# When the column is transposed and who issues the row vectors: reordering the v stage of a graph layer kernel

## The chip, the cores and the metric

The kernel runs on one core of one Trainium2 chip. The metric is the device time of one execution in microseconds (us), median of several executions. All times below are in us unless marked ns.

## The reference

For each of B = 8 batches, x is 1024 x 512 (N nodes, D features), and the layer computes, in float32:

```python
h = relu(layernorm(x))
z_l, z_g, v = h @ W_lang.T, h @ W_grav.T, h @ W_V.T
A_l = relu(zn @ zn.T) * not_eye            # zn: rows of z_l divided by their norm
A_g = exp(-max(sq_n + sq_m - 2 z_g @ z_g.T, 0) / (2 sigma^2)) * not_eye
K   = w_l * rownorm(A_l * adj) + (1 - w_l) * rownorm(A_g * adj)
out = x + (K @ v) @ W_O.T
```

adj (1024 x 1024) is shared by all batches.

## The kernel before

Every large product is made of float16 halves in three passes (high x high, high x low, low x high), so that TensorE (PE) has most of the work. W_O is folded into W_V once at the start. One batch goes through these stages on PE:

- **diag**: 4 pieces with the diagonal tiles of both Gram matrices (128 short matmuls), in two parts (`diag` and cross). GpSimd splits the cross part into 16-bit planes, SyncE (SP) turns them by a DMA transpose, ScalarE merges the turned planes back (`merge_halves`, L827, one per piece), and GpSimd adds them to the diagonal tiles (L665, `diag_whole`).
- **v**: 8 pieces of 12 matmuls (v = h W). ScalarE evacuates the high half of each piece (`high`, L698), VectorE (DVE) the low half (`low`, L873). Between them, one small PE transpose (`colT`, L1134) turns the column of norms and squares `col` (DVE, L1033 to L1037), ScalarE copies it to SBUF (L766), and it is written to a DRAM scratch (`write_row`, L499) and loaded back broadcast to all 128 partitions as `rows` (`load_rows`, L504, 1 MB in SBUF).
- **off**: 20 pieces of the upper triangle of both Gram matrices, four tiles or fewer each. DVE finishes each piece with `col` and `rows` (`finish`, L1044). The first finish waits for `rows_loaded` and `diag_whole`.
- then the z products of the **next** batch, interleaved with the aggregation K v of this one.

All pieces go through a ring of four PSUM banks: a piece can start when the piece four places ahead of it has been read out. The fifth off piece therefore waits for DVE's first finish.

The normalised rows h of the next batch are made during the v stage, one tile (128 rows) at a time: GpSimd computes mean and scale (`layernorm`), ScalarE normalises (`make_h`, L703) and writes the high half (`high_h`, L712), DVE the low half (`low_h`, L879) and the statistics of the tile two further on, and SP transposes the tile into hT (`transpose_h`, L454) and loads the x tile four further on (`load_xl`, L445). There are two `hn` buffers, so `high_h` of tile i waits until the transpose of tile i - 2 has landed.

The order of all this is written out by hand: `order(last)` gives one sequence of pieces that PE, ScalarE and DVE all follow, `H_AT` says behind which piece an h tile is made, `HALVES_AT` behind which v piece the merges stand, `COLT_AT` ahead of which piece the column is transposed. SP's queue has its own order in `batch`: `load_xl` of four tiles, the four plane transposes, then the h tiles with the row write and load ahead of tile `ROW_WRITE` = 2. In the last batch there are no h tiles; three v pieces stand ahead of the off pieces and five behind, the column is transposed ahead of off piece 0, and SP writes and loads the rows and then issues four loads of adj rows (512 KB each) and six of x tiles (256 KB each) for the end of the kernel.

Of the kernel before, what the change touches and what calls it, by code (L numbers as in the profile page):

```python
# [36 lines left out]
P = 128  # L37
# [13 lines left out]
def gnn_kernel(nc, x, adj, w_lang, w_grav, w_v, w_o, gate_logit, log_sigma, out):  # L51
# [28 lines left out]
    def ends_row(k):  # L80
        return k == OFF - 1 or off_pieces[k + 1][1] != off_pieces[k][1]
# [9 lines left out]
    DG = 2 * T // HB  # L91

    V_LATE = 5
    H_AT = {("v", 3): 0, ("v", 4): 1, ("v", 5): 2, ("v", 6): 3, ("v", 7): 4, ("off", 0): 5, ("off", 2): 6, ("off", 3): 7}
    HALVES_AT = {0: (0, 1), 1: (2, 3)}
    COLT_AT = {False: ("v", 4), True: ("off", 0)}

    def order(last):

# [26 lines left out]
        return [2 * s + 1] if s < T - 1 else [ZT - 1] if s == T else []  # L126


    ROW_WRITE = 2

    MASK_AT = {5: (0, L), 7: (0, G), 9: (1, L), 11: (1, G)}
    MERGE_AT = {6: (L, 1), 8: (G, 1), 14: (L, 2), 16: (G, 2)}
# [12 lines left out]
    with ExitStack() as ctx:  # L145
# [122 lines left out]
        def nth(per_batch, b, i):  # L268

            return b * per_batch + (i + 1)  # L270
# [171 lines left out]
        def _(sp):  # L442
# [48 lines left out]
            for i in range(2):  # L491
                load_xr(0, i)

            def write_row(b):

                if b > 0:
                    sp.wait_ge(rows_loaded, 16 * b)
                sp.wait_ge(colT_ready, nth(1, b, 0))
                sp.dma_start(row_dram.rearrange("m (t p) -> (m t) p", p=P), colT[:, :]).then_inc(row_written, 16)  # L499

            def load_rows(b):

                sp.wait_ge(row_written, 16 * (b + 1))
                sp.dma_start(rows[:, :, :].rearrange("p m n -> p (m n)"),  # L504
                             bass.AP(row_dram.tensor, 0, [[0, P], [1, 2 * N]])).then_inc(rows_loaded, 16)

            def turn_halves(b, k):

                sp.wait_ge(half_split, nth(DG, b, k))
# [2 lines left out]

            def batch(b, last):
                if not last:
                    for i in range(XL):
                        load_xl(b + 1, i)
                for k in range(DG):
                    turn_halves(b, k)
                if last:
                    write_row(b)  # L520
                    load_rows(b)
                    for i in range(2 * AB, T):
                        sp.dma_start(adj_row(b, i)[0], adj[i * P:(i + 1) * P, :]).then_inc(adj_held[i - 2 * AB], 16)
                    for i in range(2, T):
                        sp.dma_start(out_row(b, i), x[b, i * P:(i + 1) * P, :]).then_inc(xr_held[i - 2], 16)
                if not last:
                    for i in range(T):
                        if i == ROW_WRITE:
                            write_row(b)
                            load_rows(b)  # L530
                        transpose_h(b, i)
                        if i + XL < T:

                            load_xl(b + 1, i + XL)
                def transposes(i):

                    for part, split in ((HI, k_hi), (LO, k_split)):
                        sp.wait_ge(split, nth(T, b, i))
                        sp.sem_inc(kt_begun, 1)
                        rowT, landed_, n = kt_at(b, i)  # L540
                        sp.dma_start_transpose(rowT[:, part, :, :], kn_of[i % 2][:, part, :]).then_inc(landed_, 16)

                def next_xr(i):

                    sp.wait_ge(stored[i % 2], 16 * nth(T // 2, b, i // 2))
                    load_xr(b + (i + 2) // T, (i + 2) % T)

                def transpose_planes(i):

                    if i > 1:  # L550
                        sp.wait_ge(merged[G], nth(T - 1, b, i - 2))
                    sp.wait_ge(planes_ready, nth(T - 1, b, i - 1))
                    sp.sem_inc(plane_begun, 1)
                    sp.dma_start_transpose(planeT[:, 0:4 * i * P].rearrange("p (c n) -> p c n", n=P),
                                           plane[:, 0:4 * i * P]).then_inc(plane_landed, 16)

                for i in range(AB, 2 * AB):
                    transpose_planes(i - 1)
                    load_adj(b, i)
                lag = 5 if last else 2  # L560
                for s in range(T + lag):

                    if s < T:
                        transposes(s)
                    if s >= lag and last:
                        store(b, s - lag)
                    if not last and 0 < s < T - 1:
                        load_adj(b, s + 3)
                    if s >= lag and not last:
                        store(b, s - lag)  # L570
                    if s + 3 < (RAW_FROM if last else T):
                        transpose_planes(s + 3)
                    if s >= lag and not last:
                        next_xr(s - lag)
# [9 lines left out]
        def _(pool):  # L584
# [67 lines left out]
            def batch(b, last):  # L652
                for k in range(DG):
                    pool.wait_ge(half_ready, nth(DG, b, k))
                    nc.gpsimd.tensor_copy(by_plane(half_planes(0, k)), diag_words(k)).then_inc(half_split, 1)  # L655
                pool.wait_ge(sq_ready, nth(2, b, 0))
                nc.gpsimd.tensor_tensor(nrm[:, :], sq[:, L, :], half_pos[:, :], ALU.pow).then_inc(nrm_ready, 1)
                if not last:
                    steps[0] = 0
                    for i in range(2):  # L660
                        layernorm(b + 1, i)
                for k in range(DG):
                    pool.wait_ge(sq_ready, nth(2, b, k // 2))
                    pool.wait_ge(half_turned, nth(DG, b, k))
                    nc.gpsimd.tensor_tensor(diag_at(k), diag_at(k), four(half_turned_at(k)), ALU.add).then_inc(diag_whole, 1)  # L665
                if not last:
                    for i in range(2, T):
                        layernorm(b + 1, i)
                if last:
                    for i in range(2 * AB, T):  # L670
                        clear_held(i)
                for m in (L, G):
                    split_planes(b, m, 1)
                for i in range(AB, RAW_FROM if last else T + AB):
                    if i < T:
                        for m in (L, G):
                            split_planes(b, m, i)
                    if not last or i < 2 * AB:
                        clear_diagonal(b, i)
                if last:  # L680
                    for i in range(BY_ACT):
                        if i < 2:
                            pool.wait_ge(xr_loaded[i % 2], 16 * nth(T // 2, b, i // 2))
                        else:
                            pool.wait_ge(xr_held[i - 2], 16)
                        pool.wait_ge(out_scaled, i + 1)
                        nc.gpsimd.tensor_tensor(out_row(b, i), out_row(b, i), scaled_row(i), ALU.add).then_inc(out_summed, 1)
# [7 lines left out]
        def _(act):  # L695
# [61 lines left out]
            def batch(b, last):  # L757
# [5 lines left out]
                for kind, k in order(last)[DG:]:  # L763
# [3 lines left out]
                    if kind == "v":  # L767
                        if last and k == T - V_LATE:
                            exp_row(b, T - 1)
                            high_row(b, last, 1)  # L770
                        high("v", b, k, where["v", k][0])
                        for g in HALVES_AT.get(k, ()):
                            merge_halves(b, g)
                        if not last and k == 1:
                            make_h(b + 1, 0, xl[:, 0, :])
                        if last and k == T - 2:
                            scale_language(b, 2)
                        if last and k == T - 1:
                            high_row(b, last, 2)
                            scale_language(b, 3)  # L780
                        if last:
                            for m, i in LATE_MERGE.get(k, ()):
                                merge_planes(b, m, i)
                    if kind == "h":
                        convert_h(b, k)
                    if kind == "off" and ends_row(k):
                        exp_row(b, off_pieces[k][1])
                    if kind == "off" and k in MERGE_AT:
# [28 lines left out]
            def high_row(b, last, i):  # L817
                act.wait_ge(k_ready, nth(T, b, i))
                if i > 1:
                    rowT, landed_, n = kt_at(B - 1 if last else b, i - 2)  # L820
                    act.wait_ge(landed_, n if last else kt_landed(b, i - 2))
                nc.scalar.activation(kn_of[i % 2][:, HI, :], masked(L, i), ACT.Copy).then_inc(k_hi, 1)

            def merge_halves(b, k):

# [516 lines left out]
```

## Time and profile before

| | us |
|---|---|
| median of 3 runs | 1229.78 |
| lowest and highest | 1227.69, 1234.11 |
| profiled execution, own time | 1233.26 |
| its span, first to last instruction | 1231.4 |
| PE busy | 1211.6 (98%) |
| DVE busy | 854.9 (69%) |
| ScalarE busy | 568.1 (46%) |
| GpSimd busy | 360.8 (29%) |
| DMA queue, share of 16 engines | 63.4% |

The mean granted clock of TensorE is 0.999. The profiled execution's own time is 1.86 us more than its span.

### The profile page before, as it was taken

The page shows a single profiled execution, that of the slowest core. Times are in us where ns is not written, and L with a number is a line of the kernel's source. Part 1 is how long each engine was busy: PE and PEld are TensorE (multiplying, and loading weights), DVE is VectorE, ACT ScalarE, POOL GpSimd, SP SyncE. Part 2 cuts the span into 40 slices and gives each one's busy share as a digit, 9 for nine tenths or more (in the row PEclk, how much of TensorE's full clock was granted, in tenths as well). Part 3 has the DMA queues.
Part 4 walks back from the last instruction along what each step waited for, and adds up shares of the span by engine and source line. Part 5 has one row for each costly group of instructions (what it writes and reads, how often), then busy time and mean ns, then how long its engine had stood idle before and what let it go on. Part 6 is the DMA issues. An engine that isn't in the chain of part 4 may idle for free.

```text
span 1231.4 us, 18750 instructions
## 1 busy us (share of the span) xinstructions
PE 1211.6 (98%) x6943; PEld 625.4 (51%) x6943; DVE 854.9 (69%) x2035; ACT 568.1 (46%) x719; POOL 360.8 (29%) x663
## 2 busy tenths in 40 slices
PE   8999999999999999999999999999999999999998
PEld 4555544555445554545445454454544545445544
DVE  5567876678757777558765687755876468765775
ACT  4354454534535455254462645525455344543443
POOL 3034131532306213052231513234132432313203
PEclk9999999999999999999999999999999999999999
DMA  7026488565867469474696747875488664985554
GB/s 290 1 35 142 108 185 191 139 141 116 200 168 158 113 129 208 140 169 92 144 211 165 152 90 168 192 168 129 97 180 192 140 142 108 189 190 146 161 84 121
DMA packets 376058, 181.39 MB, mean 147 GB/s; under 512 B 340000, under 2 KB 340128, under 8 KB 374944
## 3 DMA queue, kind: packets, MB, share of 16 engines
q1 hardware_dynamic: 375968, 180.21, 63.4%
q8 instruction: 54, 0.88, 0.3%
q14 instruction: 36, 0.29, 0.1%
HBM read 79.69 MB, written 16.84 MB: 78 GB/s over the span
## 4 chain that ended last, share of the span: by engine, by line
PE 77%; DMA 8%; DVE 6%; ACT 4%; SPq 2%; issue 1%; POOL 0%; DVEq 0%; ACTq 0%
PE bank L1147 53%; PE bank L1299 24%; DMA hT<-hn 3%; DMA planeT<-plane 3%; ACT mask_g L827 2%; DMA row_dram<-colT 1%; DVE hn L879 1%; DVE v L873 1%; SPq L445 1%; DMA out_dram<-xr 1%; DMA tri<-in_L_gnn_W_lang_dram 1%; DVE stats L887 1%; SPq L454 1%; ACT v L698 0%; DVE W L904 0%
## 5 line engine op out<-in xcount | busy, mean ns | idle before, releaser
L1147 PE MATMUL bank<-zT 128*128 128x128 f16 (+3 forms) x2944 | 354.1, 282 | 7.5 <-DVE tri L1044 7.5
L1147 PE MATMUL bank<-hT,W 128*128 128x512 f16 x1536 | 341.7, 379 | 0.7 <-issue 0.7
L1147 PEld LDWEIGHTS bank<-zT 128*128 128x128 f16 x2944 | 230.0, 98 | 134.0 <-DVE tri L1044 10.3
L1147 PEld LDWEIGHTS bank<-hT,W 128*128 128x128 f16 x1536 | 150.0, 98 | 179.6 <-issue 1.5
L1299 PE MATMUL bank<-v,KT 128*128 128x512 f16 x1056 | 235.1, 379 | 1.5 <-DVE v L873 1.5
L648 POOL COPY plane<-tri 128x256 uint16<-128x256 uint16 (+3 forms) x190 | 148.5, 817 | 248.7 <-DMA planeT<-plane 234.6
L841 ACT ACTIVATE mask_l<-mask_l,wr 128x1024 f32<-128x1024 f32 x64 | 73.4, 1147 | 232.1 <-DVE wr L990 232.1
L1147 PE MATMUL bank<-W,hT 128*128 128x512 f16 x768 | 168.0, 379 | 0.0
L1299 PEld LDWEIGHTS bank<-v,KT 128*128 128x128 f16 x1056 | 103.2, 98 | 126.2 <-DVE v L873 2.0
L873 DVE TENSOR_TENSOR zT<-bank,zT 128x512 f16<-128x512 f32 x128 | 87.4, 687 | 93.2 <-ACT zT L698 93.2
L995 DVE SCALAR_TENSOR_TENSOR mask_l<-mask_g,wr,mask_l 128x1024 f32<-128x1024 f32 x64 | 85.7, 1338 | 57.5 <-ACT mask_l L841 57.2
L1147 PEld LDWEIGHTS bank<-W,hT 128*128 128x128 f16 x768 | 74.7, 98 | 87.7
L698 ACT ACTIVATE zT<-bank 128x512 f16<-128x512 f32 x128 | 70.3, 582 | 90.6 <-PE bank L1147 90.6
L626 POOL TENSOR_SCALAR_AFFINE_SELECT adjm<-adjm 128x128 f32<-128x128 f32 x60 | 26.5, 442 | 266.2 <-DMA adjm<-in_adj_dram 254.5
L1044 DVE SCALAR_TENSOR_TENSOR tri<-bank,col,rows 128x512 f32<-128x512 f32 (+3 forms) x160 | 90.6, 582 | 15.0 <-PE bank L1147 14.7
L836 ACT ACTIVATE mask_l<-planeT 128x256 uint16<-128x256 uint16 (+6 forms) x53 | 69.6, 1313 | 40.2 <-DMA planeT<-plane 40.2
L850 ACT ACTIVATE tri<-tri,beta 128x1024 f32<-128x1024 f32 (+3 forms) x64 | 49.3, 770 | 79.6 <-DVE tri L1044 79.5
L1299 PE MATMUL bank<-v,rows 128*128 128x512 f16 x360 | 80.1, 379 | 0.0
L655 POOL COPY plane<-tri 128x1024 uint16<-128x1024 uint16 x24 | 25.0, 1043 | 173.9 <-DVE tri L1010 173.9
L1120 DVE SCALAR_TENSOR_TENSOR xr<-bank,vun,xr 128x512 f32<-128x512 f32 x56 | 41.7, 745 | 48.2 <-PE bank L1299 46.1
L879 DVE TENSOR_TENSOR hn<-xl,hn 128x512 f16<-128x512 f32 x56 | 41.2, 736 | 46.2 <-ACT hn L712 46.2
L873 DVE TENSOR_TENSOR v<-bank,v 128x512 f16<-128x512 f32 x64 | 43.1, 682 | 42.7 <-ACT v L698 42.6
(115 smaller groups left out, 1205.3 us busy)
## 6 DMA issues: line engine op xcount, KB each, us to landing
adjm<-in_adj_dram SPq DMA_DIRECT2D x60, 512.0 KB, 3.8
xl<-in_x_dram SPq DMA_DIRECT2D x60, 256.0 KB, 4.0
xr<-in_x_dram SPq DMA_DIRECT2D x58, 256.0 KB, 2.9
out_dram<-xr SPq DMA_DIRECT2D x58, 256.0 KB, 2.4
rows<-row_dram SPq DMA_DIRECT2D x8, 1024.0 KB, 5.5
v<-in_x_dram SPq DMA_DIRECT2D x4, 512.0 KB, 9.5
W<-in_adj_dram SPq DMA_DIRECT2D x4, 512.0 KB, 7.0
planeT<-plane SPq DMA_TRANSPOSE x77, 4.6
```

What stands on the lines that cost most here:

```text
L648: ins = nc.gpsimd.tensor_copy(planes_of(plane, m, i)[:, :, j:j + n, :], words)
L698: nc.scalar.activation(split_target(kind, k, HI), split_source(kind, where), ACT.Copy).then_inc(hi_ready[kind], 1)
L836: nc.scalar.activation(halves(masked(m, i)[:, 0:i * P].bitcast(U16).rearrange("p (j f) -> p j f", j=i)), planes_of(planeT, m, i), ACT.Copy ...
L841: nc.scalar.activation(masked(L, i), masked(L, i), ACT.Copy, scale=wr[:, i % 2, L:L + 1]).then_inc(lscaled, 1)
L850: nc.scalar.activation(t, t, ACT.Exp, scale=beta[:, 0:1]).then_inc(exp_ready, 1)
L873: nc.vector.tensor_tensor(split_target(kind, k, LO), split_source(kind, where), split_target(kind, k, HI), ALU.subtract).then_inc(lo_ready ...
L879: nc.vector.tensor_tensor(hn_part(i, LO), xl[:, i % XL, :], hn_part(i, HI), ALU.subtract).then_inc(lo_ready["h"], 1)
L995: nc.vector.scalar_tensor_tensor(masked(L, i), masked(G, i), wr[:, i % 2, G:G + 1], masked(L, i), ALU.mult, ALU.add).then_inc(k_ready, 1)
L1044: return nc.vector.scalar_tensor_tensor(tri_at(m, i, j, n), src, col[:, m, i:i + 1], rows[:, m, j * P:(j + n) * P], op, op)
L1120: nc.vector.scalar_tensor_tensor(out_row(b, i), product_bank(i, last)[:, :], vun[:, 0:1], out_row(b, i), ALU.mult, ALU.add).then_inc(out_r ...
L1147: last = nc.tensor.matmul(dst, lhs(pl), rhs(pr), start=at == 0, stop=at == n - 1)
L1299: last = nc.tensor.matmul(product_bank(i, last_batch)[:, :], rowT[:, pl, j, :], v[:, pr, j, :], start=at == 0, stop=at == T * len(PASSES) - 1)
```

## The change

In all batches but the last:
- the merges of the turned diagonal planes stand behind v piece 2 (two), 3 and 4, where all four stood behind pieces 0 and 1;
- the h tiles 0 to 4 are made behind v pieces 2 to 6, where it was 3 to 7; tiles 5 to 7 stay behind off pieces 0, 2 and 3;
- the column is transposed ahead of v piece 3, where it was 4;
- ScalarE issues the row write behind v piece 4 and the row load behind v piece 5, where SP did it ahead of h tile 2;
- SP loads two x tiles ahead of the plane transposes and two behind them, where it was four ahead;
- GpSimd makes the scales of tiles 2 and 3 between its additions to the diagonal tiles.

In the last batch the only change is that ScalarE issues the row write and load, at off piece 0, so that SP's four adj and six x loads no longer stand behind them.

```diff
-    H_AT = {("v", 3): 0, ("v", 4): 1, ("v", 5): 2, ("v", 6): 3, ("v", 7): 4, ("off", 0): 5, ("off", 2): 6, ("off", 3): 7}
-    HALVES_AT = {0: (0, 1), 1: (2, 3)}
-    COLT_AT = {False: ("v", 4), True: ("off", 0)}
+    H_AT = {("v", 2): 0, ("v", 3): 1, ("v", 4): 2, ("v", 5): 3, ("v", 6): 4, ("off", 0): 5, ("off", 2): 6, ("off", 3): 7}
+    HALVES_AT = {False: {2: (0, 1), 3: (2,), 4: (3,)}, True: {0: (0, 1), 1: (2, 3)}}
+    COLT_AT = {False: ("v", 3), True: ("off", 0)}
...
-    ROW_WRITE = 2
+    ROW_WRITE, ROW_LOAD = 4, 5
...
             def batch(b, last):
                 if not last:
-                    for i in range(XL):
+                    for i in range(2):
                         load_xl(b + 1, i)
                 for k in range(DG):
                     turn_halves(b, k)
+                if not last:
+                    for i in range(2, XL):
+                        load_xl(b + 1, i)
                 if last:
-                    write_row(b)
-                    load_rows(b)
                     for i in range(2 * AB, T):
                         sp.dma_start(adj_row(b, i)[0], adj[i * P:(i + 1) * P, :]).then_inc(adj_held[i - 2 * AB], 16)
...
                 if not last:
                     for i in range(T):
-                        if i == ROW_WRITE:
-                            write_row(b)
-                            load_rows(b)
                         transpose_h(b, i)
...
                 for k in range(DG):
+                    if not last and k > 1:
+                        layernorm(b + 1, k)
                     pool.wait_ge(sq_ready, nth(2, b, k // 2))
                     pool.wait_ge(half_turned, nth(DG, b, k))
                     nc.gpsimd.tensor_tensor(diag_at(k), diag_at(k), four(half_turned_at(k)), ALU.add).then_inc(diag_whole, 1)
                 if not last:
-                    for i in range(2, T):
+                    for i in range(DG, T):
                         layernorm(b + 1, i)
...
                         high("v", b, k, where["v", k][0])
-                        for g in HALVES_AT.get(k, ()):
+                        if not last and k == ROW_WRITE:
+                            write_row(b)
+                        if not last and k == ROW_LOAD:
+                            load_rows(b)
+                        for g in HALVES_AT[last].get(k, ()):
                             merge_halves(b, g)
...
                     if kind == "h":
                         convert_h(b, k)
+                    if last and (kind, k) == ("off", 0):
+                        write_row(b)
+                        load_rows(b)
...
+            def write_row(b):
+
+                if b > 0:
+                    act.wait_ge(rows_loaded, 16 * b)
+                act.wait_ge(colT_ready, nth(1, b, 0))
+                nc.scalar.dma_start(row_dram.rearrange("m (t p) -> (m t) p", p=P), colT[:, :]).then_inc(row_written, 16)
+
+            def load_rows(b):
+
+                act.wait_ge(row_written, 16 * (b + 1))
+                nc.scalar.dma_start(rows[:, :, :].rearrange("p m n -> p (m n)"),
+                                    bass.AP(row_dram.tensor, 0, [[0, P], [1, 2 * N]])).then_inc(rows_loaded, 16)
```

## Rows read from the trace of the kernel before

**Rows 1.** The page, part 1: busy us of each engine.

```profile
PE 1211.6 (98%) x6943; PEld 625.4 (51%) x6943; DVE 854.9 (69%) x2035; ACT 568.1 (46%) x719; POOL 360.8 (29%) x663
```

**Rows 2.** Waits of PE over the whole span: total, times, longest.

```profile
PE bank L1147 <- DVE tri L1044: 7.5, 6, 2.4
```

**Rows 3.** Timeline of PE (start, duration): diag stage of batches 0, 1, 2, 7.

```profile
72.33 7.31 PE L1147 MATMUL bank<-zT 128*128 128x128 f16 x128
...
220.60 7.31 PE L1147 MATMUL bank<-zT 128*128 128x128 f16 x128
...
367.90 7.31 PE L1147 MATMUL bank<-zT 128*128 128x128 f16 x128
...
1113.68 7.31 PE L1147 MATMUL bank<-zT 128*128 128x128 f16 x128
```

**Rows 4.** Timeline of PE in batch 3: off pieces 0 to 3, and what follows.

```profile
544.86 9.24 PE L1147 MATMUL bank<-zT 128*128 128x512 f16 x48
556.46 5.76 PE L1147 MATMUL bank<-zT 128*128 128x512 f16 x24 [2.36 <-DVE tri L1044]
```

**Rows 5.** Windows of batch 3: stretch, length, busy us, granted clock, DMA.

```profile
558.00:560.00 2.00, 2.00 (x6) 0.76 (x5) 2.00 (x5) 1.01 (x3) 1.76 (x6) 0.50 0.95 126
```

**Rows 6.** Chain that ended last: start, duration, in batches 3 and 5.

```profile
547.18 6.07 DMA hT<-hn
556.46 39.58 PE bank L1147 x240
...
855.13 37.89 PE bank L1147 x240
```

**Rows 7.** Timeline of ScalarE in batch 1: merges, an h tile.

```profile
231.11 2.56 ACT L827 ACTIVATE mask_g<-planeT 128x1024 uint16<-128x1024 uint16 x2
...
238.81 0.62 ACT L712 ACTIVATE hn<-xl 128x512 f16<-128x512 f32 x1
```

**Rows 8.** Timeline of GpSimd in batch 1: the four additions.

```profile
235.55 4.96 POOL L665 TENSOR_TENSOR tri<-tri,mask_g 128x512 f32<-128x512 f32 x4
```

**Rows 9.** Timeline of SP in batch 1: the row load.

```profile
247.65 0.34 SPq L504 DMA_DIRECT2D rows<-row_dram  x1
```

**Rows 10.** Timelines of PE and DVE in batch 0: v stage and column.

```profile
79.48 10.52 PE L1147 MATMUL bank<-W,hT 128*128 128x512 f16 x48
89.91 0.28 PE L1134 MATMUL bank<-ident,col 128*16 128x128 f32 x1
...
89.69 0.17 DVE L1037 TENSOR_SCALAR col<-sq 128x8 f32<-128x8 f32 x1
```

**Rows 11.** Timelines of PE and DVE in batch 1: v stage and column.

```profile
227.75 10.52 PE L1147 MATMUL bank<-W,hT 128*128 128x512 f16 x48
...
234.34 0.22 DVE L1033 TENSOR_SCALAR nrm<-nrm,wun 128x8 f32<-128x8 f32 x1
...
234.98 0.16 DVE L1037 TENSOR_SCALAR col<-sq 128x8 f32<-128x8 f32 x1
```

**Rows 12.** Timelines in the last batch: PE, ScalarE, DVE, SP.

```profile
1128.71 31.60 PE L1147 MATMUL bank<-zT 128*128 128x512 f16 x185
...
1129.88 0.25 ACT L766 ACTIVATE colT<-bank 16x128 f32<-16x128 f32 x1
...
1125.84 1.07 DVE L1033 TENSOR_SCALAR nrm<-nrm,wun 128x8 f32<-128x8 f32 x1
...
1136.80 0.35 DVE L1044 SCALAR_TENSOR_TENSOR tri<-tri,col,rows 128x128 f32<-128x128 f32 x1 [6.08 <-DMA rows<-row_dram]
...
1123.97 1.23 SPq L511 DMA_TRANSPOSE kn<-kn  x1
1130.21 0.34 SPq L499 DMA_DIRECT2D row_dram<-colT  x1
1132.14 0.34 SPq L504 DMA_DIRECT2D rows<-row_dram  x1
```

**Rows 13.** Windows of the last batch: columns as in rows 5, GB/s last.

```profile
1136.00:1140.00 4.00, 4.00 (x23) 1.98 (x21) 3.20 (x7) 0.18 (x1) 0.68 (x2) 1.00 1.00 383
```

More of the change, by code:

```diff
@@ L492, in _ @@
                 load_xr(0, i)
[L494 to L505, printed above, removed]
             def turn_halves(b, k):
```

## The prediction

> **What bounds the kernel now.** I read the page first: PE is busy 98% of the span, the other engines far less [rows 1]. So the time is PE's work plus the gaps in it, and the change alters no PE work; the question is which gaps go and which come. The view of PE's waits names the one large group inside the batches: 7.5 us in 6 waits for DVE's finish of the off pieces, the longest 2.4 [rows 2]. PE's timeline shows where: off pieces 0 to 3 take 9.24 us, then the fifth waits for its bank, 2.36 us in batch 3 [rows 4].
>
> What these gaps cost in full I take from the batch period, the distance between two diag stages. Batch 1 has no gap: 367.90 - 220.60 = 147.30. From batch 0 to the last there are seven periods, 1113.68 - 72.33 = 1041.35, against 7 x 147.30 = 1031.10 [rows 3]. The seven together lose 10.25 us. Of this 7.5 is the waiting and most of the rest is a slower TensorE behind one wait: after the 2.36 us in batch 3 the granted clock was 0.50 in a 2 us stretch, its lower level of 1.2 GHz [rows 5], and the same 240 matmuls took 39.58 us where batch 5 needs 37.89, so 1.69 [rows 6]. Without any of these the profiled execution would have taken 1233.26 - 10.25 = 1223.0. I sum against that own time; it is 3.5 above the median of the runs, whose gaps and clock need not be the same ones, so I take no correction for it and let the range carry it.
>
> **Why the finish is late.** The chain of waits in batch 3 runs through the transpose of h tile 2, issued at 547.18 and landing 6.07 later [rows 6]. ScalarE's high half of h tile 4 needs that buffer; in the hand-written order it stands ahead of the first finish. From landing (553.25) to PE's restart (556.46) it is 3.2 us [rows 4, 6]. The off pieces start 27.98 after the diag stage (below), so batch 3's began at 544.86 - 27.98 = 516.88, and the transpose goes out at +30.3, lands at +36.4, and PE restarts at +39.6 where it wanted to at 27.98 + 9.24 = +37.2.
>
> **Part 1: order of merges, h tiles and column, batches 0 to 6.** All times from the diag stage's start, durations from batch 1. The v stage starts at 227.75 - 220.60 = +7.15 [rows 3, 11]. Its four pieces fill 10.52 with the tail of the last matmul, 10.36 without, so 2.59 each [rows 10]; eight and the column's 0.1 give 7.15 + 20.72 + 0.11 = +27.98. The new order on ScalarE, which gets v piece 2 at +14.9: a merge is 1.2 net (two take 2.4) [rows 7]; a high half about 0.5 net, an h tile about 1.2 (high half and the next normalising). Piece 2: 0.5 + 2.4 + 1.2, to +19.1. Column copy 0.2, piece 3: 0.5 + 1.2 + 1.2, to +22.2. Piece 4: 0.5, the row write, 1.2 and tile 2's high half, +24.7; DVE's half 0.6; the transpose of tile 2 goes out at +25.4, 4.9 us earlier than in batch 3. Even with the same 6.07 to land and the same 3.2 behind it, and 0.5 for v piece 7 that now stands between, the first finish frees the bank at +35.2, against +37.2 wanted. All of the 10.25 goes. A gain beyond it is excluded: no other waits are touched.
>
> What lies beside it: v pieces are read out up to 3 us later than now (piece 4 is on PE until +20.2, read at +22.7), but PE needs a bank only 10.4 us after the piece, so this hides; cover gone, each us costs one. GpSimd's additions (1.25 each, four in 4.96 [rows 8]) now wait for merges that end at +24.2, so the last is done by about +26; two scales in between change nothing before +35. Two x loads stand behind the plane transposes, about +12 to +13; the first of them is wanted by DVE at +19.
>
> **Part 2: ScalarE issues write and load.** No row shows ScalarE issuing a DMA; SP's rows have 0.34 each [rows 12], SP's transposes 1.23 at most [rows 12]. I take 0.34: 0.7 per batch on an engine 46% busy, on slack of about 2 us; at 1.23 each it would be 1.8 more on the chain above, +37.0, still within +37.2. The load goes out at about +25.9 instead of 247.65 - 220.60 = +27.05 [rows 3, 9], so `rows` isn't later. ScalarE reaches it 3 us behind the write, so the wait for the write is mostly gone by then.
>
> **Part 3: the column ahead of v piece 3.** DVE finishes `col` in batch 1 at 235.14, +14.54; PE now wants it at 227.75 + 3 x 2.59 = +14.92: margin 0.38 [rows 11]. In batch 0 DVE is behind with scalars and weights of the start: `col` is ready at 89.86, just as PE arrives, 79.48 + 10.36 = 89.84; its transpose starts at 89.91 [rows 10]. One piece earlier PE arrives at 79.48 + 7.77 = 87.25 and **waits 2.65 us** for 89.91. Nothing in the change moves DVE's work ahead of `col`. Bounds: 2.3 if DVE gains a little, 2.8 with the restart.
>
> **Part 4: the last batch.** Off pieces 0 to 3 start at 1128.71, so piece 4 wants its bank at 1137.95; the first finish starts when the rows land, 1136.80, and ends about 1137.82 [rows 12]. Margin 0.1: each us by which rows come later is a us of PE. Now SP issues four adj and six x loads right behind its last plane transpose, at 1125.20 [rows 12]. That is 4 x 0.52 + 6 x 0.26 = 3.67 MB; the DMA engines moved 383 GB/s in the stretch where such loads ran [rows 13], so they need 9.6 us: to about 1135.4. The row write (1.9 us, 1130.21 to 1132.14) and the row load (4.66 to landing) [rows 12] now run inside that traffic. Ends: no loss at all, if small and early transfers are not held up; if they had to wait until the loads are through, 1135.4 + 1.0 + 4.66, some 4.3 us later. If the two queues share equally, the write loses about 0.5 and the load, started near 1133.3 with 0.8 MB of the others left, moves at half rate for 4 us and loses about 1.5 to 2. I take **2.1**, the sharing: either end would need one queue to have the engines to itself, and no row shows that for two queues.
>
> The Trainium skill (DMA: Bandwidth & Descriptors, Issuing engines are not separate DMA queues) says that transfers started by different engines run on the same 16 DMA engines and interleave, and that another issuer saves only issue time. By that rule the last batch loses about the 2.1, not nothing; the profile here has no second queue to show it.
>
> **Sum.** 1223.0 + 2.65 (column, batch 0) + 0.2 (restart; what a period loses above its wait) + 2.1 (rows, last batch) = 1228.0.
>
> **Rivals.**
> - The clock falls behind the new 2.65 us wait. For it: it is longer than the 2.36 that was followed by the lower clock. Against it: one wait of six was followed so, and the 240 matmuls behind batch 5's wait ran at the full 37.89. Price 1.69 [rows 6]: 1229.7. Chance 0.22.
> - Nothing new is paid: DVE reaches `col` sooner, and rows come in time. Then 1223.0 to 1223.5. For it: bounds above reach zero in part 4; against it: part 3 rests on PE's and DVE's own rows. With only part 4 free it is 1225.9, inside the forecast's range. Chance of 1223.6 or less 0.12.
> - The order does not help: tile 2's transpose and the row load, now on two queues and 0.5 us apart, slow each other so that the transpose takes not 6.07 but 8 or more. From 8.1 on, waits come back. With all of batches 1 to 6 losing what they lose now (9.3): 1228.0 + 9.3 = 1237.3; with half, 1232.7. Chance 0.12, half of it above 1235.9.
> - The other side, slower: the column is late in every batch. The margin is 0.38. DVE's L1033 took 1.07 in the last batch and 0.22 in batch 1 [rows 11, 12]; with two such operations slowed, `col` comes 1.6 later, PE waits 1.2 in each of six batches: 1228.0 + 7.3 = 1235.3. It decides from 1.3 per batch. Against it: GpSimd's additions, which ran beside that slow one, start later in the new order, not earlier. Chance 0.07.
>
> The forecast itself has 0.47, its own range 1226 to 1230.5. A change of 0.5%, 6.1 us, is about what a measurement of this kernel can tell from none: faster means under 1223.6, slower over 1235.9. Faster: the second rival, 0.12. Slower: half of the third and half of the fourth, 0.10. Same 0.78. Range for 8 in 10: 1224 to 1233, from part 4 free and a little less in the median run, to the clock's fall with half of the old waits.
>
> **What would show it.** In the profile after: no PE wait for L1044 in batches 0 to 6, and their periods at 147.3, batch 0's at about 150.1; PE waits for DVE's L1037 ahead of the column's transpose once, 2.65, in batch 0; in the last batch PE waits for the first finish about 2, and the row load takes more than 4.66. The transpose of h tile 2 goes out at about +25.4. Wrong if: PE waits for the column in other batches, periods stay above 147.3, or a granted clock below 1 costs more than one such 1.7.

## The result, and the profile after

The changed kernel takes 1234.91 us (median of 20 runs, 1232.45 to 1238.58), the kernel before 1228.22 in 20 runs beside them (1225.17 to 1234.11): ratio 1.0048, 95% interval 1.0038 to 1.0058. That is 6.7 us slower, outside the range of 1224 to 1233, and on the other side of no change than the 1228.0 that was forecast from 1229.78. Only runs within 1.5% of a kernel's fastest count in the ratios, which matters for e11 alone.

PE's waits in the changed kernel (total, times, longest; L1051 is the first finish, before L1044; L1044 is now `col`, L880 the low half of a v piece):

```profile
PE bank L1154 <- DVE tri L1051: 4.3, 1, 4.3
PE bank L1141 <- DVE col L1044: 2.5, 1, 2.5
PE bank L1154 <- DVE v L880: 0.7, 1, 0.7
```

The six waits for DVE's finish of the off pieces in [rows 2] (five of them for the first finish of a batch) have become one, and a wait for the column and one for a v piece have come. Where they lie shows the timeline of PE (start, duration):

```profile
74.39 7.31 PE L1154 MATMUL bank<-zT 128*128 128x128 f16 x128
91.97 0.28 PE L1141 MATMUL bank<-ident,col 128*16 128x128 f32 x1 [2.50 <-DVE col L1044]
...
224.35 7.31 PE L1154 MATMUL bank<-zT 128*128 128x128 f16 x128
...
371.65 7.31 PE L1154 MATMUL bank<-zT 128*128 128x128 f16 x128
...
407.61 29.48 PE L1154 MATMUL bank<-zT 128*128 128x384 f16 x204 [0.69 <-DVE v L880]
...
519.81 7.31 PE L1154 MATMUL bank<-zT 128*128 128x128 f16 x128
...
1108.99 7.31 PE L1154 MATMUL bank<-zT 128*128 128x128 f16 x128
...
1137.53 29.99 PE L1154 MATMUL bank<-zT 128*128 128x512 f16 x192 [4.27 <-DVE tri L1051]
```

The periods, against the 147.30 of [rows 3]: batch 0 takes 149.96 (+2.66, the column), batch 1 147.30, batch 2 148.16 (+0.86, the v piece), and the other four 147.3 each. Together the seven lose 3.5 where [rows 3] lose 10.25. But from the last diag stage to the end of the span it is 1233.5 - 1108.99 = 124.5, before 1231.4 - 1113.68 = 117.7: the last batch costs 6.8 more. 4.3 of it is the wait, the rest TensorE's clock behind it. The windows of the last batch (stretch, length, busy us of PE, PEld, DVE, ScalarE, GpSimd, granted clock, DMA share, GB/s) show it:

```profile
1130.00:1132.00 2.00, 2.00 (x13) 1.02 (x11) 0.00 (x0) 0.00 (x0) 0.29 (x1) 1.00 1.09 410
...
1138.00:1140.00 2.00, 2.00 (x6) 0.69 (x5) 1.70 (x4) 0.53 (x1) 0.00 (x0) 0.50 0.00 0
1140.00:1142.00 2.00, 2.00 (x6) 0.76 (x5) 0.00 (x0) 0.62 (x1) 0.40 (x1) 0.50 0.00 0
```

The clock is at its full 2.4 GHz ahead of the wait and at its lower level of 1.2 GHz behind it. What the first finish waits for is in the timelines of ScalarE, of its DMA queue and of DVE, and in the DMA issues of the stretch (last number: us to landing):

```profile
1125.52 0.34 ACTq L823 DMA_DIRECT2D row_dram<-colT  x1
1130.57 0.34 ACTq L828 DMA_DIRECT2D rows<-row_dram  x1
```

```profile
1136.46 0.35 DVE L1051 SCALAR_TENSOR_TENSOR tri<-tri,col,rows 128x128 f32<-128x128 f32 x1 [10.43 <-DMA rows<-row_dram]
```

```profile
rows<-row_dram ACTq DMA_DIRECT2D x1, 1024.0 KB, 5.8
row_dram<-colT ACTq DMA_DIRECT2D x1, 8.0 KB, 5.0
```

In [rows 12] the load was issued 1.93 us after the write, and the first finish started 4.66 after the load's issue. Now it is 5.05 and 5.89: 3.1 and 1.2 more. These two are called the write's and the load's loss below.

SP's ten loads of the last batch are in the timeline of its queue, and their times to landing among the DMA issues (here `W` holds the adj rows, `xl` and `hn` the x tiles):

```profile
1120.57 2.01 SPq L511 DMA_DIRECT2D W<-in_adj_dram  x4
1122.61 2.13 SPq L513 DMA_DIRECT2D xl<-in_x_dram  x4
1124.78 1.17 SPq L513 DMA_DIRECT2D hn<-in_x_dram  x2
...
xl<-in_x_dram SPq DMA_DIRECT2D x4, 256.0 KB, 8.1
```

The write did not wait for all ten. By the packets of its queue it moved from 1129.0 to 1130.0, when those of the four adj loads had ended (1128.6), and it was back by 1130.57; the six x loads, issued from 1122.6 to 1125.5 and so ahead of it too, landed after it, from 1130.7 to 1133.9.

The profiled execution's own time is 1235.18, and it adds up: 1223.0 (no wait inside the batches) + 2.66 + 0.86 + 6.8 + 2.1 for a later start of the first diag stage (74.39 against 72.33; it was at 72.05 to 73.86 in the profiles of all eleven experiments, so this one is later than any, and why it is has not been looked into) - 0.2 between span and own time = 1235.2.

### The profile page after: what moved, and what is told of

It is laid out like the page before. It is cut to its first block, busy times and chain, and to the rows that moved or that the text cites. A ratio compares the mean times of both kernels' runs of the same rounds, so it can differ in the third digit from the quotient of the medians.

```text
span 1233.5 us, 18750 instructions
## 1 busy us (share of the span) xinstructions
PE 1214.1 (98%) x6943; PEld 626.6 (51%) x6943; DVE 865.3 (70%) x2035; ACT 567.8 (46%) x719; POOL 363.9 (30%) x663
## 4 chain that ended last, share of the span: by engine, by line
PE 90%; DVE 4%; ACT 2%; DMA 2%; issue 1%; SPq 0%; POOL 0%; ACTq 0%; DVEq 0%; POOLq 0%
PE bank L1154 64%; PE bank L1306 24%; PE bank L1208 1%; ACT mask_g L834 1%; PE bank L1141 1%; DVE mask_l L1024 1%; DMA rows<-row_dram 0%; DMA hT<-hn 0%; DVE W L911 0%; DMA row_dram<-colT 0%; DMA tri<-in_L_gnn_W_O_dram 0%; ACT mask_l L848 0%; DVE hn L886 0%; DVE kn L1007 0%; ACT v L685 0%
## 5 line engine op out<-in xcount | busy, mean ns | idle before, releaser
L633 POOL COPY plane<-tri 128x256 uint16<-128x256 uint16 (+3 forms) x190 | 146.0, 803 | 272.1 <-DMA planeT<-plane 242.9
L880 DVE TENSOR_TENSOR zT<-bank,zT 128x512 f16<-128x512 f32 x128 | 87.3, 687 | 92.2 <-ACT zT L685 92.2
L685 ACT ACTIVATE zT<-bank 128x512 f16<-128x512 f32 x128 | 70.3, 582 | 90.8 <-PE bank L1154 90.8
L1051 DVE SCALAR_TENSOR_TENSOR tri<-bank,col,rows 128x512 f32<-128x512 f32 (+3 forms) x160 | 90.8, 584 | 24.8 <-PE bank L1154 24.7
L611 POOL TENSOR_SCALAR_AFFINE_SELECT adjm<-adjm 128x128 f32<-128x128 f32 x60 | 29.3, 489 | 263.2 <-DMA adjm<-in_adj_dram 261.1
L886 DVE TENSOR_TENSOR hn<-xl,hn 128x512 f16<-128x512 f32 x56 | 49.5, 883 | 43.2 <-ACT hn L699 43.0
L690 ACT ACTIVATE xl<-xl,ln 128x512 f32<-128x512 f32 x56 | 45.3, 809 | 53.0 <-POOL ln L598 53.0
```

What stands on the lines that cost most here:

```text
L633: ins = nc.gpsimd.tensor_copy(planes_of(plane, m, i)[:, :, j:j + n, :], words)
L685: nc.scalar.activation(split_target(kind, k, HI), split_source(kind, where), ACT.Copy).then_inc(hi_ready[kind], 1)
L690: nc.scalar.activation(t, t, ACT.Relu, bias=ln[:, i, 3:4], scale=ln[:, i, 1:2]).then_inc(h_ready, 1)
L880: nc.vector.tensor_tensor(split_target(kind, k, LO), split_source(kind, where), split_target(kind, k, HI), ALU.subtract).then_inc(lo_ready ...
L886: nc.vector.tensor_tensor(hn_part(i, LO), xl[:, i % XL, :], hn_part(i, HI), ALU.subtract).then_inc(lo_ready["h"], 1)
L1051: return nc.vector.scalar_tensor_tensor(tri_at(m, i, j, n), src, col[:, m, i:i + 1], rows[:, m, j * P:(j + n) * P], op, op)
```

## The experiments

Eleven kernels, each compared with runs of the kernel before on the same chip (its medians: 1228.77 beside e1 to e4, 1229.00 beside e5 to e8, 1228.45 beside e9 to e11). The theory after the result: the last batch holds the loss, since its row write and load run inside SP's ten loads. The rivals: the new order in the v stage costs it; ScalarE's queue is slower in itself. What is read from a profile below is read from one execution of each kernel.

**e1: the last batch's rows back on SP, ahead of the ten loads.**

```diff
 # changed kernel, SP
                 if last:
+                    write_row(b)
+                    load_rows(b)
                     for i in range(2 * AB, T):
 # changed kernel, ScalarE: the call at off piece 0 is taken out
```

> The changed kernel, but SP writes and loads the rows of the last batch, ahead of its ten loads, as before. Theory 1 (the last batch holds the loss: row write and load run inside 3.7 MB of other loads, first finish 4.3 us late, then 2.5 us of slower TensorE): about 6.8 us less than the changed kernel's 1234.9, so about 1228; PE's wait in the last batch gone, the 2.5 us wait for the column in batch 0 still there. Rival (the new order in the v stage of all batches costs the time, the last batch little): stays at 1233 to 1235.

Measured: 1228.43 (10 runs), ratio to before 0.9998, interval 0.9987 to 1.0009. The whole loss is gone. The chain of waits has this in the last batch (start, duration):

```profile
1124.62 2.04 DMA row_dram<-colT
...
1126.68 4.84 DMA rows<-row_dram
...
1132.68 35.32 PE bank L1166 x228
```

Write and load are back at 2.04 and 4.84, and the 228 matmuls behind the first finish take 35.32. In the changed kernel the same ones took 2.46 more:

```profile
1137.53 37.78 PE bank L1154 x228
```

That is the price of the clock. The 2.5 wait for the column is still in e1, and so are 1.0 in two waits for v pieces and 0.3 for the first finish of the last batch.

**e2: the kernel before, with only the last batch's write and load on ScalarE.**

```diff
 # kernel before
-                    write_row(b)          # SP, last batch
-                    load_rows(b)
+                    if last and (kind, k) == ("off", 0):    # ScalarE
+                        write_row(b)
+                        load_rows(b)
```

> The kernel before, with only the last batch's row write and load moved to ScalarE and so behind SP's ten loads. Theory 1: 6.8 us more than the 1228.2 of before, so about 1235, with row write near 5 us and row load near 5.8 us to landing and a PE wait of 4.3 us. Rival (the loss needs the new v stage): 1228 to 1229.

Measured: 1233.66 (10 runs), ratio 1.0044, interval 1.0025 to 1.0063. That part alone brings 4.9 of the 6.7; its interval, 3.1 to 7.7, holds all of it. The chain:

```profile
1128.14 5.88 DMA row_dram<-colT
...
1140.08 37.00 PE bank L1161 x228
```

The write took 5.9 and the load 4.9, PE's wait in the last batch was 4.2, and the 228 matmuls behind it took 37.00 against e1's 35.32, so 1.7 for a lower clock: 5.9 in the profiled execution, 4.9 in the medians, less than the 6.8 I had expected.

**e3: the column of batch 0 ahead of v piece 4.**

```diff
-                    if (kind, k) == COLT_AT[last]:
+                    if (kind, k) == (("v", 4) if b == 0 else COLT_AT[last]):    # PE and ScalarE
```

> The changed kernel with the column of batch 0 alone transposed ahead of v piece 4, as before. Theory 1: the 2.5 us wait of PE in batch 0 goes and nothing comes in its place: 1234.9 - 2.6 = 1232.3. Rival (the wait moves into the next stage, since the rows of batch 0 come later): no gain, 1234 to 1235.

Measured: 1234.69 (5 runs), ratio 1.0047, interval 1.0031 to 1.0064. The rival's number came, not its mechanism: the wait is gone, and only 0.2 of the median with it, in 5 runs. Batch 0's period in the profile is +1.85 instead of +2.66; PE waits 1.2 in two waits for v pieces instead. The chain in batch 0 shows why:

```profile
104.47 0.20 POOL ln L598
...
104.70 0.81 ACT xl L690
105.51 0.49 ACT v L685
...
106.03 0.70 DVE v L880
...
106.78 2.76 PE bank L1154 x12
```

ScalarE stands at `make_h` (L690) until GpSimd has the tile's scale, and the read-out of the next v piece (L685) is behind it. In the changed kernel PE's wait for the column covered this. The 0.8 that batch 0 saves is lost again in this execution in batches 2 and 5, to longer waits for v pieces (1.06 and 0.23, against 0.69 and none in the changed kernel).

**e4: ScalarE issues, but SP's ten loads wait for the rows.**

```diff
 # changed kernel, SP
                 if last:
+                    sp.wait_ge(rows_loaded, 16 * B)
                     for i in range(2 * AB, T):
```

> The changed kernel with ScalarE still issuing the row write and load of the last batch, but SP's ten loads wait until the rows have landed. If sharing the DMA engines is the cause (theory 1): write back near 1.9 us, load near 4.6, about 1228. Rival (the other queue is itself slower to start or to land): write and load stay long, 1231 to 1235.

Measured: 1228.70 (10 runs), ratio 0.9995, interval 0.9984 to 1.0005. The chain:

```profile
1125.28 1.88 DMA row_dram<-colT
1127.17 4.73 DMA rows<-row_dram
```

ScalarE's queue is no slower than SP's here (e1: 2.04 and 4.84); the ten loads are the cause.

**e9: SP writes the row ahead of its loads, ScalarE loads it.**

```diff
 # changed kernel: SP, last batch
+                    write_row(b)
                     for i in range(2 * AB, T):
 # ScalarE, off piece 0
-                        write_row(b)
                         load_rows(b)
```

> The changed kernel, but in the last batch SP writes the row, ahead of its ten loads, and ScalarE loads it back. Splits the loss of the last batch between the two transfers. If the small write behind the large loads is the larger part: write back to about 1.9 us, the load beside the loads at 5.8 to 7 us: PE waits 1 to 2.5 us, median 1230 to 1232. Rival (the load is the larger part, since now nearly all of the 3.7 MB runs beside it): load over 8 us, median 1233 or more.

Measured: 1233.85 (10 runs), ratio 1.0048, interval 1.0032 to 1.0064. The rival holds: the write is short, but nearly all of the ten loads now run beside the load, and it pays nearly what both had paid. The chain:

```profile
1127.64 1.59 DMA row_dram<-colT
1129.26 8.42 DMA rows<-row_dram
```

So it is nearly no matter which of the two is inside the traffic: together they lose about 4 us, 3.1 + 1.2 in the changed kernel and 3.8 here. PE waited 3.4 for it, with no fall of the clock. The profiled execution loses 3.0 more in batch 5, which is not of the last batch: there the row load took 8.1, and behind it tile 2's transpose:

```profile
840.98 7.75 DMA hT<-hn
```

Batch 5 has the order and the queues of the changed kernel, so this can happen there too.

**e10: only the four adj loads ahead.**

```diff
 # changed kernel, SP, last batch: behind the four adj loads
+                    sp.wait_ge(rows_loaded, 16 * B)
                     for i in range(2, T):
```

> The changed kernel, but only the four adj loads (2.1 MB) of the last batch go ahead; SP's six x loads wait until the rows have landed. At the rate of 380 to 410 GB/s the four are through about 6.5 us after their first issue, some 1.5 us after the row write is issued. Theory (the write waits for what is in the engines' queues ahead of it): write 2.5 to 3.5 us, load near 4.7, PE waits 1 to 1.6: 1229.5 to 1230.5. Rival (any traffic ahead costs the full 3 us): 1233.

Measured: 1230.53 (10 runs), ratio 1.0014, interval 0.9998 to 1.0030, at the upper end of the expected band, but not as expected: the load is back at 4.75, the write still took 4.4, and PE waited 2.6, not 1 to 1.6. The window:

```profile
1127.50:1128.00 0.50, 0.50 (x5) 0.31 (x4) 0.00 (x0) 0.00 (x0) 0.13 (x1) 1.00 0.00 0
```

The DMA's GB/s fell to nothing at about 1127.5 and the write, issued at 1124.87, landed at 1129.23, a usual write's time later. So the four adj loads ahead of it bring 2.4 of the 3.1 that the write lost in the changed kernel. The six x loads bring the rest, and with it the load's 1.2.

**e7: the changed order of the v stage with all rows on SP.** The last batch as in e1.

```diff
 # e1, SP, batches 0 to 6; ScalarE's calls behind v pieces 4 and 5 taken out
                     for i in range(T):
+                        if i == 2:
+                            write_row(b)
+                            load_rows(b)
                         transpose_h(b, i)
```

> e1 (last batch on SP) with SP also writing and loading the rows of batches 0 to 6, ahead of tile 2's transpose. Only the order of the v stage differs from the kernel before. If the order is what took the old waits away: same as e1, 1228.4, periods of batches 3 to 6 at 147.3. Rival (ScalarE's queue is what took them away): waits for L1051's line are back, 1230 to 1235.

Measured: 1241.00 (4 runs), ratio 1.0089, interval 1.0066 to 1.0113. The time lies above both that were expected. The rival is right that the order alone doesn't do it, but the waits are not the old ones. PE's waits, and in batch 2 SP's queue and the chain:

```profile
PE bank L1165 <- DVE v L891: 9.9, 6, 2.5
```

```profile
400.13 0.34 SPq L504 DMA_DIRECT2D rows<-row_dram  x1
```

```profile
400.59 7.45 DMA hT<-hn
```

SP comes to the row write only behind tile 1's transpose and an x load, and waits for it; then tile 2's transpose goes out 0.46 behind the 1 MB load and takes 7.45. `high_h` of tile 4 waits for it, and in the changed order v piece 7's read-out stands behind `high_h`; PE wants that bank for the fourth off piece, about 2 us before it wants the first finish. The same late transpose as before now holds a bank that is due sooner. In the changed kernel tile 2's transpose of batch 2 goes out at the same time, 27.5 after the diag stage's start in both (399.13 - 371.65; 400.59 - 373.08), but the load 1.5 earlier (+25.6 against +27.05), and the transpose takes 5.64:

```profile
399.13 5.64 DMA hT<-hn
```

So the order wins only together with a queue that gets the row write and load out sooner. e7 also shows the clock falling behind the column's wait in batch 0 (timeline and windows of PE):

```profile
90.39 14.58 PE L1165 MATMUL bank<-W,hT 128*128 128x512 f16 x60
```

```profile
90.00:92.00 2.00, 1.78 (x5) 0.72 (x6) 1.36 (x4) 2.00 (x4) 0.68 (x4) 0.50 0.21 82
```

In the changed kernel the same 60 matmuls took 13.11 behind the same wait: 1.5 less, at the full clock.

**e8: the old order with ScalarE's queue.**

```diff
 # kernel before
-    ROW_WRITE = 2
+    ROW_WRITE, ROW_LOAD = 4, 5        # v pieces, on ScalarE; SP's calls in batches 0 to 6 taken out
```

> The kernel before, with ScalarE writing the rows of batches 0 to 6 behind v piece 4 and loading them behind v piece 5, the order otherwise as before, and the last batch on SP. If the order matters and the queue does not: waits for the first finish stay as before or shrink by what SP's two issues and its wait for the write cost tile 2's transpose (2.3 us, from 547.18 back to about 544.9), which alone may remove them: 1225 to 1229. Rival (load and transpose on two queues slow each other): waits grow, over 1230.

Measured: 1243.26 (4 runs, 1237.93 to 1250.42), ratio 1.0125, interval 1.0085 to 1.0164. The rival holds. In batch 1 SP issues tile 1's transpose at 243.28 and ScalarE the row load at 243.73. The chain, and the stretch's DMA issues:

```profile
243.28 15.34 DMA hT<-hn
```

```profile
rows<-row_dram ACTq DMA_DIRECT2D x1, 1024.0 KB, 14.7
```

In the kernel before tile 1's transpose takes 3.0 to 3.6 and the load 5.4 to 7.4; here, issued 0.45 us apart on two queues, they took 15.3 and 14.7. In five of the seven batches the load took 7.8 to 14.7.

**e5 and e6: a version meant to beat both.** e1 and e3 together, and tile 4 out of the way of v piece 7's read-out.

```diff
-    H_AT = {("v", 2): 0, ("v", 3): 1, ("v", 4): 2, ("v", 5): 3, ("v", 6): 4, ("off", 0): 5, ("off", 2): 6, ("off", 3): 7}
+    H_AT = {("v", 2): 0, ("v", 3): 1, ("v", 4): 2, ("v", 5): 3, ("off", 0): 4, ("off", 1): 5, ("off", 2): 6, ("off", 3): 7}   # e5
+    H_AT = {("v", 2): 0, ("v", 3): 1, ("v", 4): 2, ("v", 5): 3, ("v", 7): 4, ("off", 0): 5, ("off", 2): 6, ("off", 3): 7}   # e6
```

> A version meant to beat both: the changed kernel with the last batch's rows on SP (as e1), the column of batch 0 ahead of v piece 4 (as e3), and h tiles 4 and 5 behind off pieces 0 and 1 instead of v piece 6 and off piece 0, so that neither v piece 7's read-out nor the first finish stands behind the wait for tile 2's transpose. Theory: the 0.7 to 1.0 us waits of PE for L880 in batches 1 and 2 go, the first finish comes no later; only some 1 to 2 us in batch 0 is left: 1225 to 1226.5. Rival (later tiles 4 and 5 delay the z stage, or the finish of off pieces): waits appear in the off stage, 1228 or more.

> As e5, but tile 4 behind v piece 7 and tile 5 behind off piece 0. v piece 7 is read out ahead of the wait for tile 2's transpose; the first finish still stands behind it. Theory: the waits for L880 on v piece 7 go, the first finish is about 0.9 us ahead of need in the batch with the latest transpose: 1225.5 to 1227. Rival: the first finish is late again by about 1 us in some batches, as in the kernel before: 1228.

Measured: e5 1225.83 (12 runs, 1224.91 to 1226.82), ratio to before 0.9972, interval 0.9960 to 0.9984; e6 1225.03 (10 runs, 1224.28 to 1226.51), ratio 0.9964, interval 0.9950 to 0.9977. Both beat both kernels; e6 is a little under its band. PE's waits for DVE inside the batches, in e6:

```profile
PE bank L1166 <- DVE v L892: 1.2, 2, 1.0
```

Both waits are in batch 0, whose period is +1.63; the other six are at 147.3. There is no wait for the first finish. The runs spread over 2.2 us, those of the kernel before on the same chip over 7.8 (1226.05 to 1233.85).

**e11: e6 with the row load behind v piece 6.**

```diff
-    ROW_WRITE, ROW_LOAD = 4, 5
+    ROW_WRITE, ROW_LOAD = 4, 6
```

> e6, with ScalarE's row load of batches 0 to 6 behind v piece 6 instead of 5, so that it is issued 1.5 to 2 us after the transpose of h tile 2 and beside that of tile 3, where in e6 it goes out between the transposes. In e8, where load and transpose were issued 0.5 us apart, both took about 15 us in one batch. Theory (a transpose of one queue and a load of the other, in flight together, hold each other up): several transposes and loads over 8 us, median over 1235. Rival (e8's long ones had another cause, the load is merely 3 us later): 1225 to 1227.

Measured: 1237.25, 1245.77, 1261.11 and 1262.81 (4 runs); the ratio, from the first two, is 1.0102, interval 1.0047 to 1.0158. The executions of this kernel differ far more than those of any other, and the profiled one is the one of 1261.11, so only the direction and the rough size are to be read. Timelines of SP, of ScalarE's queue and of PE in batch 0 of the profiled one, and the issue of that stretch:

```profile
102.27 1.24 SPq L454 DMA_TRANSPOSE hT<-hn  x1
...
104.26 1.24 SPq L454 DMA_TRANSPOSE hT<-hn  x1
```

```profile
104.67 0.37 ACTq L840 DMA_DIRECT2D rows<-row_dram  x1
```

```profile
121.16 5.02 PE L1166 MATMUL bank<-zT 128*128 128x512 f16 x12 [9.70 <-DVE tri L1063]
```

```profile
rows<-row_dram ACTq DMA_DIRECT2D x1, 1024.0 KB, 15.3
```

The load, issued 0.4 us behind tile 3's transpose, lands after 15.3 us, and PE waits 9.7 for the first finish. The load took over 8 us in five of the seven batches, as the theory had it. One piece later in ScalarE's order turned 1225 into 1237 at the least. In the windows of the stretch the DMA engines are busy for 0.68 of the time and move only 46 GB/s (second last number the DMA share, last the GB/s):

```profile
108.00:110.00 2.00, 2.00 (x12) 0.98 (x11) 0.00 (x0) 0.00 (x0) 0.00 (x0) 1.00 0.68 46
```

## Why the prediction was wrong

**What bounds the kernel** held: PE's work is unchanged, and the level without waits, 1223.0, is what e6 comes down to (1225.03 - 1.6 in batch 0 = 1223.4). What didn't hold is the way to the direction. The median run of before (1228.6, the mean of its four medians) loses 1228.6 - 1223.4 = 5.2, not the 10.25 of the profiled execution; I noted the 3.5 between them and took no correction. So there was half as much to win.

**Part 1, the order**: the old waits went in batches 0 to 6, as predicted, and one of a new kind came in batch 2. Three steps were off. Tile 2's transpose goes out at 251.84 - 224.35 = +27.5, not +25.4: I left out that ScalarE waits 1.22 us for GpSimd's scale at tile 2, and DVE's low half took 1.46, not 0.6. I also compared with batch 3, where it went out at +30.3; in batch 1 of the kernel before it goes out at +27.5 as well:

```profile
248.11 1.25 SPq L454 DMA_TRANSPOSE hT<-hn  x1
```

What changed in batch 1 is how long it takes, 6.06 before and 4.36 now, since the row load no longer stands 0.46 ahead of it but 1.9; I had kept the 6.07. Batch 2 is alike (7.99 and 5.64); in batches 3 and 5 it also goes out 2.8 and 2.4 earlier, not 4.9. So a part of the old waits went for a reason that my sum did not have, and that part is luck. And the slack was measured to the wrong bank. I counted v piece 7 as 0.5 us ahead of the first finish, due at +37.2; but its own bank is due for the fourth off piece, 2 us earlier, and its read-out stands behind the wait for that transpose: a wait of 0.7 here, two of together 1.0 in e1.

**Part 2, ScalarE's queue**: costing it at nothing was right for this place and wrong as a rule, and its gain, the row load out 1.2 to 1.9 earlier than with the same order on SP (e7, batches 1 to 6), was in no term of mine either. The third rival's mechanism, transpose and load on two queues slowing each other, is real: I gave it 8 us as a threshold, and e8 and e11 show 15. The changed kernel mostly escapes it by where its load falls (not in batch 5 of e9). SP's and ScalarE's queues in batch 1:

```profile
246.83 1.24 SPq L454 DMA_TRANSPOSE hT<-hn  x1
...
251.84 1.24 SPq L454 DMA_TRANSPOSE hT<-hn  x1
```

```profile
249.92 0.34 ACTq L828 DMA_DIRECT2D rows<-row_dram  x1
```

The load goes out 3.1 behind tile 1's transpose, 1.0 ahead of its landing, and 1.9 ahead of tile 2's. That was in neither my sum nor my argument.

**Part 3, the column**: 2.65 predicted, 2.50 of wait and 2.66 of period measured. Its price in the kernel is less: without it batch 0 is only 0.8 shorter (e3), since the read-outs of v pieces 6 and 7 are late there anyway.

**Part 4, the last batch, is the step that failed**: "I take 2.1, the sharing". Measured: 4.27 of wait (write +3.1, load +1.2) and 2.46 of clock, 6.8 together. The term that was mis-sized is the write's: taken at +0.5, it lost 3.1. A transfer's size is not what it waits for: e10 shows it landing only when the 2.1 MB of the four adj loads are through, and e9 that the load pays about the same if the write doesn't. The upper end I had named, 4.3, is the measured wait by luck. It had the write wait until all ten loads are through, and the write was back ahead of six of them. Its sum has a slip too: 1125.20 + 9.6 is 1134.8, not 1135.4, which makes that end 3.7; and by my own figures the load would start at 1132.6, not 1133.3. The rule of the Trainium skill that I cited (DMA: Bandwidth & Descriptors, Issuing engines are not separate DMA queues) held in the last batch: another issuer bought nothing (1228.70 in e4, 1228.43 in e1), and ScalarE's write landed between SP's adj loads and its x loads. The equal split that I made of it was mine, and gave half of the measured wait. In batches 0 to 6 the other issuer did buy something (e7 against e1), by not standing behind SP's transposes.

**The rival of the clock** came in the wrong place. I priced it at 1.69 behind the new 2.5 us wait in batch 0, where the clock stayed up in the changed kernel's profile (it fell there in e7's, for 1.5); it fell behind the 4.3 us one. The sum with the measured terms, 1223.0 + 2.7 + 0.9 + 6.8 = 1233.4, lies just outside the range, which never added the clock and the 4.3 up for the same place. The median is 1.5 above that sum; the late start of the profiled execution may be part of it, or a late transpose as in batch 5 of e9, and this rest stays open.

## What to carry to other kernels

When a transfer on the critical path moves to another queue, list what its old place held back: here the ten loads behind it started well before it and it ran into them. A small transfer issued behind megabytes of another queue can wait for a good part of them; price it by what stands ahead of it, not by its size. And one profile's total of waits is not the median run's: when the runs scatter by 9 us, price the gain from the median, and place an order's read-outs ahead of every wait that isn't theirs.

## What the runs showed of the hardware

- Thirteen times (e8, batches 1 to 6; e11, batches 0 to 6) a DMA transpose was issued on SP 0.4 to 0.5 us ahead of a 1 MB load on ScalarE's queue: the load took 5.4 to 15.3 us, nine times over 8, and the transpose 6.4 to 16.0. With the load 3.1 to 3.6 behind one transpose and 1.5 to 1.9 ahead of the next (changed kernel, batches 0 to 6) the load takes 4.8 to 6.7 and that next transpose 4.0 to 5.6; once, in batch 5 of e9, 8.1 and 7.75. On one queue, the load 0.4 to 0.8 ahead of the transpose, they take 5.0 to 7.4 and 5.6 to 8.0 (kernel before, e7). Tile 0's transpose, with none of this near it, takes 3.1 in all of them. Other x loads were in flight too, so that it is the transpose and not any transfer that matters has not been isolated.
- In the last batch an 8 KB write to DRAM took 1.6 to 2.0 us with no large load issued ahead of it (kernel before, e1, e4, e9), 4.4 behind 2.1 MB (e10), 5.0 to 5.9 behind up to 3.7 MB (changed kernel, e2, e3). In the changed kernel it landed after the four adj loads and ahead of the six x loads, though these were issued before it.
- What the clock adds to a wait of PE isn't a function of the wait's length alone. The same wait of 2.5 for the column was followed by the full clock in the changed kernel and by the lower one in e7, for 1.5 us. In the last batch the clock added 2.5 us behind 4.3 (changed kernel), 1.7 behind 4.2 (e2) and 2.5 behind 3.7 (e3), and nothing behind 3.4 (e9) and 2.6 (e10), where the 228 matmuls took 35.32 as in e1; in the kernel before it added 1.69 behind 2.36 in one batch.
